# Interleaving tiles and layers of an attention recommender on eight cores

## The diff under test

Slots follow a written order that mixes tiles and layers, with four empty stages; a slot's layer can start six stages after the layer before it. Three tiles are gathered at the start, each pair of gathers followed by a memset, and the other five with four gathers in each of the stages 4 to 13. Keys and queries come out of one weight tile, with queries in one half of the output rows and keys in the other, from 64 input rows for each group; eight DMAs copy each head's keys into a zeroed tile, where GpSimd or ScalarE multiplied by masks. The residual's bias is folded (max with minus the bias, one addition later), the layer norm's epsilon is a column of the sum, two value tiles are used where there were three, half of the dense network's low parts are made on VectorE, and the order on all engines is new. Cut to its core:

```diff
+ORDER = "0a - 1a - 2a - 0b 3a 1b 4a 2b 5a 0c 6a 1c 7a 3b 4b 2c 5b 6b 7b 3c 4c - 5c 6c 7c".split()
+ITEMS = [(int(s[0]), "abc".index(s[1])) for s in ORDER if s != "-"]
+START = [m for m, s in enumerate(ORDER) if s != "-"]
-MLP0 = SLOTS
+MLP0 = LAST + 1
-RELOAD = 10
+RELOAD = LAST_IN + 1
-ET0 = 12
+ET0 = RELOAD + 2
+GATHERS_A_STAGE = 4
+GATHER0 = 4
+PROLOGUE = 3
+def lowered_by_dve(u):
+    return u >= 16 or (u >= UB and u % 2 == 1)
...
+            def move_keys(n):
+                i = n % 2
...
+                for g in range(G):
+                    sp.wait_ge(S["kq_ready"], G * n + g + 1)
+                    for h in range(H):
+                        src = E * (1 - g) + HD * h
+                        dst = E * g + HD * h
+                        sp.dma_start(kh[i][dst:dst + HD, h, :, :].rearrange("p a f -> p (a f)"),
+                                     kq[i][src:src + HD, g, :]).then_inc(k_moved[i], 16)
...
             def stages(m):                                     # GpSimd
-                if 2 <= m + 3 < NT - 1:
-                    gather(m + 3)
...
-                if live(m) and m > EARLY:
-                    mask_keys(m)
+                for n in at(m - 1):
+                    if n >= EARLY:
...
+                gathers(m, 0)
+                if m == GATHER0 + 1:
+                    pause(RB * PROLOGUE // 2)
+                for n in at(m - 4):
...
+                    pool.tensor_tensor(rstd[:], sqs[:], mhalf[:], ALU.pow).then_inc(S["rstd_ready"], 1)
+                gathers(m, 1)
+                for c in returned_at(m):
...
+                        pool.tensor_tensor(xl[:, i, :], x[:, i, :], xh[:, i, :], ALU.subtract).then_inc(S["xl_ready"], 1)
...
-            for t in range(2):
-                gather(t)
+            for c in range(0, RB * PROLOGUE, 2):
+                gather(c)
+                gather(c + 1)
+                pause(c // 2)
...
+            def keys_and_queries(n, m):                        # TensorE
...
+                for g in range(G):
+                    pe.matmul(bank[g][:, :], wh[half[g], KQ, l, :], xh[half[g], i, :], start=True, stop=False)
+                for g in range(G):
+                    pe.matmul(bank[g][:, :], wl[half[g], KQ, l, :], xh[half[g], i, :], start=False, stop=False)
+                pe.wait_ge(*low_part(x_of(n)))
+                for g in range(G):
+                    last = pe.matmul(bank[g][:, :], wh[half[g], KQ, l, :], xl[half[g], i, :], start=False, stop=True)
...
             def stages(m):                                     # TensorE
                 todo = units_at(m)
+                for n in at(m):
+                    keys_and_queries(n, m)
+                    values_and_residual(n)
+                for n in at(m - 2):
+                    turn_probabilities(n)
                 for u in todo[0:1]:
                     unit(u)
                 for c in returned_at(m):
+                    turn_x(c, m)
+                for n in at(m - 3):
+                    turn_output(n, m)
+                for n in at(m - 1):
+                    scores(n)
                 for u in todo[1:2]:
                     unit(u)
+                for n in at(m - 3):
+                    output_projection(n)
+                for c in input_at(m):
+                    if not awaited(c):
+                        turn_x(c, m)
                 if 0 <= m - ET0 < ET_FILLS:
+                    turn_rows(m - ET0, m)
+                for n in at(m - 2):
+                    weighted_values(n)
...
             def stages(m):                                     # VectorE
+                for n in at(m - 5):
...
+                    dve.tensor_tensor(xn[:], cen[:], rstd[:]...to_broadcast([P, RB, E]), ALU.mult)
+                for n in at(m - 3):
+                    denominators(n)
+                for n in at(m - 4):
+                    output_relu(n)
+                for n in at(m - 3):
+                    normalize(n)
...
+                for n in at(m - 1):
+                    maximum(n, 0)
+                    subtract(n, 0)
+                for n in at(m - 3):
+                    output_sum(n)
+                for n in at(m - 1):
+                    maximum(n, 1)
+                    subtract(n, 1)
```

More of the change, by code:

```diff
@@ L35 @@
 RB = G * PQ
-SLOTS = NT * L
-STAGES = SLOTS + 5
 XB = 4
-EARLY = 5
 VC = E + H
 EPS = 1e-5
+ROOT = 1.0 / float(E) ** 0.5
 SCALE = 1.0 / float(HD) ** 0.5
+ORDER = "0a - 1a - 2a - 0b 3a 1b 4a 2b 5a 0c 6a 1c 7a 3b 4b 2c 5b 6b 7b 3c 4c - 5c 6c 7c".split()
+ITEMS = [(int(s[0]), "abc".index(s[1])) for s in ORDER if s != "-"]
+START = [m for m, s in enumerate(ORDER) if s != "-"]
+SLOTS = len(ITEMS)
+LAST = START[-1]
+STAGES = LAST + 6
+ITEM_AT = {m: n for n, m in enumerate(START)}
+NEXT = [ITEMS.index((t, l + 1)) if l + 1 < L else None for t, l in ITEMS]
+SOURCE = [ITEMS.index((t, l - 1)) if l else None for t, l in ITEMS]
+FINALS = [n for n in range(SLOTS) if NEXT[n] is None]
+LAST_IN = max(m for m, n in ITEM_AT.items() if SOURCE[n] is None)
+AWAITED = 4
+EARLY = 3
 KC = F * E // P
@@ L50, with at, entered, awaited @@
 UB = 4
-MLP0 = SLOTS
+MLP0 = LAST + 1
 UNITS_A_STAGE = 4
-ET0 = 12
+RELOAD = LAST_IN + 1
+ET0 = RELOAD + 2
 ET_FILLS = KC // 2
-RELOAD = 10
-PACED = 1
-QC, KCOL, VCOL, RC, OC = (i * P for i in range(5))
+KQ, VR, OUT = 0, slice(1, 3), 3
 NCOL = 3 * L + 2 + F
 GAM, BET, WF = 3 * L, 3 * L + 1, 3 * L + 2
+GATHERS_A_STAGE = 4
+GATHER0 = 4
+PROLOGUE = 3
+def at(m):
+    return [ITEM_AT[m]] if m in ITEM_AT else []
+def entered(m):
+    return sum(1 for s in START if s <= m)
 def returned_at(m):
-    return [m + 3] if 0 <= m - 5 < SLOTS else []
+    return [("returned", n) for n in at(m - 5)]
 def input_at(m):
-    return [m + 1] if 0 <= m + 1 < NT else []
+    return [("input", n) for n in at(m + 1) if SOURCE[n] is None]
+def awaited(c):
+    return c[0] == "input" and ITEMS[c[1]][0] < AWAITED
 def x_at(m):
     return returned_at(m) + input_at(m)
-def input_last(m):
-    return bool(input_at(m) and returned_at(m))
 X_ORDER = [c for m in range(-1, STAGES) for c in x_at(m)]
 X_COUNT = {c: i + 1 for i, c in enumerate(X_ORDER)}
+TURNED_IN = [c for c in X_ORDER if c[0] == "input"]
+TURNED_BACK = [c for c in X_ORDER if c[0] == "returned" and NEXT[c[1]] is not None]
+def x_of(n):
+    return ("input", n) if SOURCE[n] is None else ("returned", SOURCE[n])
+def item_of(c):
+    return c[1] if c[0] == "input" else NEXT[c[1]]
 def units_at(m):
@@ L88, in units_at, with lowered_count, build @@
     return [u for u in range(first, first + UNITS_A_STAGE) if 0 <= u < UNITS]
-def build(nc, Xi, Xv, tables, Wall, cols_in, br, bo, bfd_in, W12, mlp_cols_in, ident_in, field_base, out):
+def lowered_by_dve(u):
+    return u >= 16 or (u >= UB and u % 2 == 1)
+def lowered_count(u):
+    return sum(1 for v in range(u + 1) if lowered_by_dve(v) == lowered_by_dve(u))
+def build(nc, Xi, Xv, tables, Wkq, Wvro, cols_in, kq_cols_in, br, bo, bfd_in, W12, mlp_cols_in, ident_in, field_base, out):
     emb_rows = nc.dram_tensor("emb_rows", (G, P, F, E), F32, kind="Internal").ap()
@@ L134, in build @@
         xl = sb("xl", [P, XB, TOK], F32R, front)
-        kh = [sb(f"kh{i}", [P, PAIRS, H, F], F32, front) for i in range(2)]
+        kh = [sb(f"kh{i}", [P, H, PAIRS, F], F32, front) for i in range(2)]
     uh = sb("uh", [P, UB, UC, P], F32R)
@@ L145, in build @@
     z = sb("z", [P, NT * PAIRS])
-    kt = sb("kt", [P, TOK])
-    q = [sb(f"q{i}", [P, PAIRS, F]) for i in range(2)]
+    kq = [sb(f"kq{i}", [P, G, TOK]) for i in range(2)]
     v = [sb(f"v{i}", [P, E, G, PQ]) for i in range(2)]
-    vbd = [sb(f"vbd{i}", [P, 4, VC, RB]) for i in range(3)]
+    vbd = [sb(f"vbd{i}", [P, 4, VC, RB]) for i in range(2)]
     r = [sb(f"r{i}", [P, PQ, P]) for i in range(4)]
@@ L282, in _, with gather, pause, gathers @@
             table = tables.rearrange("f v e -> (f v) e")
[L284 to L292, removed]
+            def gather(c):
+                pool.indirect_dma_start(emb[:, c, :], None, table,
+                                        bass.IndirectOffsetOnAxis(xi[:, c:c + 1], 0)).then_inc(gathered[c // RB], 16)
+            def pause(k):
+                if k >= 1:
+                    pool.wait_ge(S["spaced"], k)
+                pool.memset(raw[:, 0, :, :], 0.0).then_inc(S["spaced"], 1)
+            def gathers(m, part):
+                first = RB * PROLOGUE + GATHERS_A_STAGE * (m - GATHER0) + 2 * part
+                if m >= GATHER0 and first < RB * NT:
+                    gather(first)
+                    gather(first + 1)
             def lower_unit(u):
@@ new lines, in copy_x @@
+                if n >= XB:
+                    act.wait_ge(S["vr_done"], n - XB + 1)
+                i = n % XB
+                if c[0] == "input":
+                    act.activation(xh[:, i, :], bank[1][:, :], ACT.Copy).then_inc(S["xh_ready"], 1)
+                    act.activation(x[:, i, :], bank[1][:, :], ACT.Copy).then_inc(S["x_ready"], 1)
+                    return
```

(233 more changed lines are left out.)

457 lines of the change are left out of this document (168 added, 289 removed).

## The program it belongs to

```python
emb = tables[jnp.arange(F), Xi] * Xv              # B=2048, F=32 fields, E=64
att = emb
for l in range(3):                                # H=4 heads of 16
    o = mha(att, Wqkv[l], bqkv[l], Wo[l], bo[l])  # softmax(q k^T / 4) v, then Wo
    o = relu(o + relu(att @ Wr.T + br))
    att = layer_norm(o, gamma, beta)
h = relu(emb.reshape(B, -1) @ W1 + b1)            # 2048 -> 1024
h = relu(h @ W2 + b2)                             # 1024 -> 512
return att.reshape(B, -1) @ Wf + bf + h @ Wd + bd
```

## The kernel as it stood

| | |
|---|---|
| time, median of 3 (lowest, highest) | 394.24 us (393.86, 397.15) |
| the profiled execution's own time | 393.35 us |
| its span (slowest core) | 391.6 us |
| busy: PE, PEld, DVE | 318.2, 279.4, 286.4 us |
| busy: ACT, POOL | 223.7, 285.8 us |
| moved by DMA | 31.01 MB, 79 GB/s on average |
| chain that ended last | PE 42%, POOL 25%, DVE 14%, issue 12%, ACT 6% |

### One profiled run, no edit

How to read it: one execution, slowest core, us unless ns; L and a number is a source line. 1 busy time by engine, 2 the same in 40 slices (tenths; PEclk the granted TensorE clock), 3 DMA queues, 4 the chain that set the end, 5 groups by cost and what they waited for, 6 DMA issues and landing times.

```text
span 391.6 us, 11321 instructions; the slowest of 8 cores (387.1 to 391.6 us)
## 1 busy us (share of the span) xinstructions
PE 318.2 (81%) x4648; PEld 279.4 (71%) x4648; DVE 286.4 (73%) x506; ACT 223.7 (57%) x375; POOL 285.8 (73%) x252
## 2 busy tenths in 40 slices
PE   0156578785785999998899888889999999999675
PEld 0144366564664888887778777778887999989675
DVE  2345245481949799999888888898999988879761
ACT  1446356574254787777776676776768754335300
POOL 4888888888896577777666666777668995956920
PEclk9996579699599899999999999999999999999888
DMA  1524334332221122593212111111121644426000
GB/s 32 95 47 101 76 59 89 81 80 62 42 67 28 55 69 72 147 320 124 61 32 55 55 56 57 55 44 48 50 76 51 174 116 157 129 89 209 6 2 0
DMA packets 35187, 31.01 MB, mean 79 GB/s; under 512 B 15808, under 2 KB 28224, under 8 KB 34880
## 3 DMA queue, kind: packets, MB, share of 16 engines
q1 hardware_dynamic: 33088, 28.19, 25.2%
q0 software_dynamic: 2048, 2.10, 3.6%
HBM read 21.89 MB, written 8.39 MB: 77 GB/s over the span
## 4 chain that ended last, share of the span: by engine, by line
PE 42%; POOL 25%; DVE 14%; issue 12%; ACT 6%; DMA 1%; SPq 0%; DVEq 0%; ACTq 0%; POOLq 0%
POOL emb L291 16%; PE bank L898 9%; POOL raw L290 7%; PE bank L908 4%; PE bank L840 4%; PE bank L768 3%; DVE y L584 3%; PE bank L769 3%; PE bank L770 3%; PE bank L884 2%; PE bank L743 2%; POOL rstd L328 2%; PE bank L726 2%; PE bank L807 2%; PE bank L786 2%
## 5 line engine op out<-in xcount | busy, mean ns | idle before, releaser
L305 POOL TENSOR_SCALAR kh<-kt,hmask 128x512 f32<-128x512 f32 x76 | 60.0, 806 | 50.7 <-ACT kt L424 50.7
L291 POOL DMA_INDIRECT emb<-in_tables,xi x64 | 63.3, 989 | 18.9 <-issue 15.0
L898 PE MATMUL bank<-vbd,pt 128*32 128x68 f32 x1536 | 57.1, 305 | 1.1 <-issue 1.0
L898 PEld LDWEIGHTS bank<-vbd,pt 128*32 128x32 f32 x1536 | 48.2, 123 | 7.2 <-issue 7.1
L328 POOL TENSOR_TENSOR rstd<-var,mhalf 128x8 f32<-128x8 f32 x24 | 39.6, 1650 | 18.9 <-DVE var L657 16.9
L297 POOL TENSOR_TENSOR ul<-raw,uh 128x1024 fp32r<-128x1024 f32 x20 | 51.6, 2607 | 0.0
L371 ACT ACTIVATE pr<-s 128x512 f32<-128x512 f32 x48 | 28.7, 633 | 21.7 <-DVE s L546 21.1
L682 DVE TENSOR_TENSOR xn<-cen,rstd 128x512 f32<-128x512 f32 x24 | 25.9, 1080 | 16.1 <-POOL rstd L328 16.1
L768 PE MATMUL bank<-eth,uh 128*128 128x256 f32 x128 | 37.3, 292 | 0.5 <-DVE h L565 0.5
L769 PE MATMUL bank<-etl,uh 128*128 128x256 f32 x128 | 36.2, 283 | 0.0
L770 PE MATMUL bank<-eth,ul 128*128 128x256 f32 x128 | 36.2, 282 | 0.0
(11 more groups left out here) (93 smaller groups left out, 895.5 us busy)
## 6 DMA issues: line engine op xcount, KB each, us to landing
raw<-in_W SPq DMA_DIRECT2D x20, 512.0 KB, 3.9
v_scratch<-v SPq DMA_DIRECT2D x24, 256.0 KB
vbd<-v_scratch SPq DMA_DIRECT2D x96, 64.0 KB
emb_rows<-emb SPq DMA_DIRECT2D x16, 128.0 KB
emb<-emb_rows SPq DMA_DIRECT2D x1, 2048.0 KB, 11.6
emb<-in_tables,xi POOLq DMA_INDIRECT x64
w<-in_Wall SPq DMA_DIRECT2D x2, 240.0 KB
bo_b<-in_bo SPq DMA_DIRECT2D x2, 96.0 KB
```

What stands on the lines that cost most here:

```text
L291: pool.indirect_dma_start(emb[:, c, :], None, table, bass.IndirectOffsetOnAxis(xi[:, c:c + 1], 0)).then_inc(gathered[t], 16)
L305: last = pool.tensor_scalar(kh[m % 2][:, :, h, :], kt[:].rearrange("p (a f) -> p a f", f=F), hmask[:, h:h + 1], 1.0, ALU.mult, ALU.mult)
L898: last = pe.matmul(bank[6 + a // 2][F * p4:F * p4 + F, c:c + VC], pt[n % 2][:, g, F * pair:F * pair + F], vbd[n % 3][:, p4, :, PQ * g + a] ...
```

## Forecast, written ahead of the run

The prediction took the kernel to wait for gathers until about 115 us, then to be bound by TensorE at 9.06 us a stage: 394 - 31 (front) - 8 (middle) - 12 (end) = 343 us, range 328 to 364.

## Measured

The kernel now needs 8.7% more time.

The changed kernel takes 429.60 us (median of 4, 426.22 to 433.50) against 394.05 us; the ratio is 1.0875, 95% interval 1.0833 to 1.0916. It is slower by 36 us. The medians are over all executions; the ratios leave out slow ones, in which one half of the chip's cores lagged at a lower clock or the time was over 1.5% above the fastest.

What follows compares the result with a forecast made beforehand.

Steps and rivals of the forecast that it cites:

- TensorE was taken to set the stage after as it did before: Steady stage: TensorE, 30.00 of 30 us busy with VectorE at 26.81, sets its 9.06 us.
- the last 19 tile-layers: Middle, after the fifth tile-layer: 201 us before, 29 more than 19 x 9.06; 13 us gained, less 5.
- Gathers that fit by time: GpSimd in a stage: 6.6 us, less 3.2 for masking, plus 4.8 for four gathers, is 8.2, within 9.06.
- The front: Start to the fifth tile-layer's weighted values: three gathered tiles needed instead of eight; near 97 us instead of 127.98, 31 gained.
- The third tile's last gather: Start: at 3.35 us a pair of paced gathers, the third tile lands near 47 us.
- Stage 6: Start: layer two of tile 0, to begin near 64 us, three stages before the fifth tile-layer's weighted values.
- The key masking: GpSimd in each stage: loses masking of 0.8 us for each of four heads, 3.2 us.
- The end: After the last tile-layer, 62.5 us before: half of GpSimd's 20 x 2.6 us of lower parts goes to VectorE, 12 gained.
- from pairing projections and from the new order: Last 19 tile-layers: pairing two 64-row projections saves TensorE 0.3 us a stage, the order a third of the excess; 13 us.
- The way to a slower time: A tile's six-stage return without slack and the key moves stretch 24 stages to 11.5 us: about 400 us; slower 0.03.
- 5 us had been allowed for them: Middle: 5 us subtracted from the 13 us gain for the four empty stages and the key moves.

## Afterwards

### Why the prediction was wrong

**The main cause.** 343 us was forecast and 429.6 measured. The change replaced a kernel that TensorE bounds (30.00 of 30 us busy at 9.06 us a stage) by one that latency bounds, in three ways that add up: the new order of instructions closes a loop over three engines (16 us come back when the probabilities are turned and copied first; 23.5 on cores 0 to 3 alone, where it is the largest of the three), the gathers inside the stages disturb GpSimd, VectorE and TensorE (21 us come back without them), and the key moves share one queue with large loads (11 us come back without them). Without all three the kernel takes 377.7 us, 16 less than before.

**The step that failed most: TensorE was taken to set the stage after as it did before.** The forecast took 193 us for the last 19 tile-layers, from 9.06 us a stage with fewer additions; they took 248.9. That the work would fit was right: in a plain stage TensorE was busy 8.67, VectorE 7.82 and GpSimd 4.21 of 10.35 us, with the granted clock at 1.00. It was no help, since the order had not been followed round. ScalarE's square waits for VectorE's centering, the copies of the probabilities stand behind the square, TensorE's scores wait for the copies, and VectorE's next maximum waits for the scores: 10.35 us in a plain stage, 12.24 with an embedding turn. Moving the square behind the copies made the plain stage 9.15 us; moving the copies behind the square in the kernel before made its stages 11.97 us and its time 446.9. With the idle time TensorE's granted clock fell too, outside the plain stages: 1.00 on all cores between 190 and 350 us before, 0.86 to 1.00 after. What this cost by itself was not tried. The Trainium skill's page "TensorE: Matmul & The Clock Gate" (Part 1: The HAM clock gate) says that idleness takes the clock to 1.2 GHz and sustained work back to 2.4; the trace agrees in kind: the 64 score matmuls took 1.96 us at a granted clock of 0.50 right after 6.24 us of waiting, and 1.15 us at 1.00 in the plain stages.

**Gathers that fit by time.** 8.2 us of GpSimd work in a 9.06 us stage was the sum, and GpSimd in fact had time over. What counted was what they moved: in two stages GpSimd's subtraction and addition, standing behind the gathers, ran into VectorE's multiply, which took 2.87 us instead of 0.68. The Trainium skill's page "SBUF — State Buffer" (Who interferes with whom) says that a VectorE instruction with two SBUF inputs and a GpSimd instruction that reads SBUF exclude each other for a whole instruction; the trace agrees, since the multiply ended 0.56 us after the second GpSimd instruction. That is the smaller part: without the gathers the 24 multiplies took 17.9 us in all instead of 23.5, and in the kernel without all three costs they took 23.4 again. The pauses of 0.2 us within the weighted values went as well (2.23 us in one piece). By place, 12 of the 21 us lay ahead of the fifth tile-layer and most of the rest in the five behind it; how they divide between these causes was not tried, nor what in a gather makes TensorE pause.

**The front.** 31 us were to be gained up to the fifth tile-layer, 6 were, and 21 without the three costs. The third tile's last gather was issued by 46.6 us, about as forecast (47). Stage 6 was put at 64 us and began at 77.7: the early stages, with one tile-layer in flight, took 17 to 20 us for each pair, and the chain of waits from 20 to 78 us names no gather.

**Right, or nearly.** The key masking did leave GpSimd (285.8 to 189.8 us busy). The end was forecast 12 us shorter and was 5. On TensorE, 13 us were forecast from pairing projections and from the new order (by the forecast's own terms, 0.3 us in 19 stages and a third of 29, it is 15); the pairing did save 0.66 us a stage, in stages that TensorE did not set. The way to a slower time that the forecast named was the return after six stages and the key moves, at 400 us. The key moves cost 11 us but not in the steady stage, which stayed at 10.35 without them; 5 us had been allowed for them and the four empty stages together. The order of slots was kept in the kernel that took 377.7 us, so it does not by itself make the change slow. But the 9 us that this kernel still loses in the middle (210 against 201 us) lie in the step across the order's last empty stage, which takes 18.50 us where the same step took 9.83 before.

### What to carry to other kernels

When all engines run one loop of stages in program order, busy sums bound the stage from below only: follow one buffer (here two banks that scores and turned probabilities share) round all engines, and ask on each what stands ahead of the instruction that frees it. A copy that another engine waits for goes ahead of one that waits for a late result. Work that fits by time into an engine's stage still moves all that stands behind it, and a small DMA on the way of the next stage does not belong in the queue with 512 KB loads.

### What the runs showed of the hardware

- Issuing one DMA of 32 KB from the queue took 574 ns (median of 192); the eight of a tile-layer took 4.83, 4.99 and 5.25 us in the three that were read, where a plain stage is 10.35 us.
- Two matmuls of 64 rows on the two halves of the array ran side by side: a pair of 512 columns took 0.50 us where one of 128 rows took 0.48. The projections of keys and queries took 0.89 us a stage in this way and 1.55 before.
- In stages in which GpSimd issued gathers, matmuls paused for 0.2 us at a time with nothing to wait for in the profile; without the gathers the pauses in the weighted values were gone. The granted clock was 1.00 around them, and one began at 174.11 us, after GpSimd's last gather instruction had ended at 173.68.
